# Four inversion operations a slot in every step, and the substitution's seven groups spread over the slots up to the one that needs them

## The chip, the cores and the metric
The kernel runs on one core of a Trainium2 chip. The metric is the device time of one execution in microseconds (us).

## The reference
The kernel computes one transformer block over x of 4 batches, 1024 positions and 128 features, with shifts, scales and gates from a conditioning vector. The attention has 16 heads of 8 features and is not the usual one. With P the causal softmax of a head, it solves a triangular system:
```python
probs = jax.nn.softmax(logits + causal_mask, axis=-1)
L = jnp.eye(s) - jnp.tril(probs, -1)
rhs = jnp.diagonal(probs, axis1=-2, axis2=-1)[..., None] * v
A = jax.scipy.linalg.solve_triangular(L, rhs, lower=True)
```
A, projected, gated and added to x, goes into a feed-forward part: a gated dense MLP and a mixture of 2048 one-row experts, of which each of 4 heads picks 8 by product keys.

## The kernel before
**Attention.** The 1024 positions are eight blocks of 128. A *step* `s_` is one block for two of the four batches, so there are 16 steps, and `block_of(s_)` is `s_ // 2`. The solution of a block needs that of the blocks above it (their weighted sums) and then a triangular solve inside the block. The exponentials are made of the transposed logits, in *chunks* of 8 tiles of 128x128 for one batch: in step `s_`, of block i, 2(i + 1) chunks a batch, two of them for the diagonal block.

**Slots.** Work is ordered by a list of 348 slots; a slot holds one chunk, or none in the ten slots behind the steps of blocks 0 to 2. In a slot TensorE makes the chunk's scores (L902, on the diagonal with the mask, L906) in the one bank `pb[1]`, ScalarE takes the exponential (L636), and a slot later TensorE makes the weighted sums (L939). Because the scores of all chunks use that bank, a chunk's scores wait for the exponential before them. Each engine has its own loop over the slots, in program order, with semaphores between.

**Maxima.** Ahead of a step its logits are made once the other way round (jobs "unit": L885, with the mask L890) for the row maxima, which VectorE takes (L1279), and when a batch's are complete, a job "turn" writes queries and maxima transposed (L866, L869), which ScalarE copies. The jobs for step `s_` are spread over the slots of step `s_ - 1`, one to two a slot, into two banks by turns: a job waits until the one two before it is reduced.

**The solve.** When the row sums of step ss are known (`sums_back`, L916, and ScalarE's copy L656), VectorE begins the inverse of the 32x32 diagonal tiles: `begin_inverse` makes reciprocals (L1307, L1308), GpSimd scales the tile by them (L551, L553), and then follow 62 operations, each dependent on the one before, 31 products (L1320) and 31 sums (L1325), of 31 to 256 elements a partition. `inv_at` says how many of them a slot has: the quota. In the loop over the slots a helper runs up to three of them before it waits for the maxima of the jobs in the second half of the slot; the rest follow behind. At the last of the 62 VectorE transposes the inverse (`turn_inverse`, L1333, `z_ready`). Then comes the substitution in seven *groups*, which alternate: `multiply_inverse` for a 32-row tile (64 matmuls, 32 columns in and 8 out, L960; ScalarE copies the result, L664), and `add_known` for the next (64 matmuls, L972; ScalarE's copy L672). Each group waits for ScalarE's copy of the one before. `groups_at` says in which slot each group stands, behind the slot's scores, jobs and weighted sums on TensorE.

The solution of step ss is needed in step ss + 2, by the weighted sums one slot behind slot `latest`. If block_of(ss + 1) is over 2, groups begin one slot behind the inverse's last and follow one a slot; those that would come after `latest` all stand in it. By the plan of before the inverses 7 to 14 have 21 slots each, of three operations. The groups of steps 6, 7 and 8 bunch in slots 146, 166 and 188, with 4, 5 and 4 groups in one slot.

The step 15 is solved behind the loop, among the first operations of the feed-forward part, which follows.

Of the kernel before, what the change touches and what calls it, by code (L numbers as in the profile page):

```python
# [70 lines left out]
def adaln_block(nc, x, wqkv, bqkv, wd, bd, wq, keys, down, up, wg, wu, wd2, cc, wmod, cst_in, out):  # L71
    ctx = ExitStack()
    with ctx:
# [172 lines left out]
        def block_of(s_):  # L246
            return s_ // 2
# [28 lines left out]
        def slot(s_, bb, n):  # L276
            return chunk_at.index(chunk(s_, bb, n))
# [92 lines left out]
        begin_at, begin_behind, inv_at, groups_at = {}, {}, {}, [[] for _ in range(LAST + 1)]  # L370

        def known_at(ss):

            return next(g_ for g_ in range(LAST) if (ss, 1) in back_at[g_]) + 1
        at = 0
        for ss in range(STEPS - 1):
            early = block_of(ss + 1) <= 2
            if early:
                begin_behind[known_at(ss)] = ss
                at = max(at, known_at(ss) + 1)  # L380
                quota = -(-NOPS // (known_at(ss + 1) + 1 - at))
            else:
                at = max(at, known_at(ss))
                begin_at[at] = ss
                quota = 3 if block_of(ss + 1) > 3 else 4
            left = NOPS
            while left:
                inv_at[at] = (ss, min(quota, left))
                left -= min(quota, left)
                at += 1  # L390
            latest = LAST if ss + 2 == STEPS else slot(ss + 2, 0, 2 * block_of(ss + 2))
            behind = 1 if block_of(ss + 1) > 2 else 0
            for k in range(7):
                groups_at[min(at + behind + k, latest)].append((ss, k))

        rT = pb[3][:, 0:512].rearrange("p (g n) -> p g n", g=4)
        solver = pb[3][:, 512:1024].rearrange("p (w b h d) -> p w b h d", w=2, b=2, h=H)
# [1159 lines left out]
```

## Time and profile before

| | us |
|---|---|
| median of 3 runs | 1949.51 |
| lowest and highest | 1944.8, 1950.9 |
| the profiled execution | 1949.32 |
| its span, first to last instruction | 1947.5 |
| TensorE matmuls busy | 1488.8 |
| VectorE busy | 1503.8 |
| ScalarE busy | 626.8 |
| mean granted TensorE clock | 0.794 |

In rows of the profile PE is TensorE (PEld its weight loads), DVE VectorE, ACT ScalarE, POOL GpSimd, SP SyncE. Times are from the span's start. A row of a timeline or of waits has the idle time ahead of the instruction in brackets, with what ended it. Busy times of TensorE are modelled and not a measure of its peak.

### The profile page before, as it was taken

How to read it: one execution, taken by the hardware profiler on the slowest of the kernel's cores; microseconds unless marked ns; L12 is line 12 of the kernel's file. 1: busy time of each engine (PE TensorE's matmuls, PEld its weight loads, DVE VectorE, ACT ScalarE, POOL GpSimd, SP SyncE). 2: the span in 40 equal slices, each digit the busy share in tenths (PEclk: the TensorE clock that was granted, in tenths of full speed). 3: DMA queues.
4: the chain of work that ended last, by engine and by line, in shares of the span. 5: the costliest groups of instructions: out<-in, count | busy, mean ns of one | idle time of the engine just before them, and what ended most of it. 6: DMA issues, size and time to landing. Idle time of an engine off the chain costs nothing.

```text
span 1947.5 us, 50215 instructions
## 1 busy us (share of the span) xinstructions
PE 1488.8 (76%) x22048; PEld 993.3 (51%) x22048; DVE 1503.8 (77%) x3595; ACT 626.8 (32%) x938; POOL 136.8 (7%) x137
## 2 busy tenths in 40 slices
PE   6665388878868777888987975778887797878776
PEld 4343155555545544554543543555656474646546
DVE  4982688878687687779688455789898989888896
ACT  2002133332443444444454462323131313232230
POOL 1000111111110110110101011000000000000000
PEclk9776667675887777677687695789899898989898
DMA  8469523220232022022021122000000000000000
GB/s 196 97 149 166 118 64 64 64 64 10 65 64 56 32 42 56 32 42 56 11 56 50 9 56 87 2 1 6 2 6 2 6 2 6 1 6 7 1 6 7
DMA packets 131422, 86.15 MB, mean 44 GB/s; under 512 B 100738, under 2 KB 118276, under 8 KB 126724
## 3 DMA queue, kind: packets, MB, share of 16 engines
q1 hardware_dynamic: 131204, 82.95, 19.2%
q8 instruction: 173, 2.83, 0.6%
q14 instruction: 45, 0.37, 0.1%
HBM read 31.54 MB, written 49.28 MB: 42 GB/s over the span
## 4 chain that ended last, share of the span: by engine, by line
DVE 44%; PE 41%; ACT 6%; issue 5%; POOL 1%; DMA 1%; SPq 1%; DVEq 0%; POOLq 0%; ACTq 0%
DVE mraw L1279 11%; DVE tb L1320 7%; DVE zb L1325 6%; PE pb L1047 5%; PE pb L960 4%; PE pb L939 4%; DVE iv L1379 3%; PE pb L1061 3%; PE pb L972 3%; PE pb L1072 3%; DVE sv L1372 3%; PE pb L902 3%; PE pb L885 2%; DVE r L1455 2%; DVE su L1466 2%
## 5 line engine op out<-in xcount | busy, mean ns | idle before, releaser
L1279 DVE TENSOR_REDUCE mraw<-pb 128x2 f32<-128x1024 f32 (+3 forms) x304 | 350.4, 1163 | 155.1 <-PE pb L890 113.9
L636 ACT ACTIVATE et<-pb 128x1024 f32<-128x1024 f32 x224 | 229.4, 1024 | 157.7 <-PE pb L902 156.7
L1320 DVE TENSOR_TENSOR tb<-cst,zb 128x31 f32<-128x31 f32 (+15 forms) x496 | 193.0, 389 | 72.3 <-POOL cst L553 59.7
L885 PE MATMUL pb<-kall,qa 64*128 64x512 bf16 (+3 forms) x768 | 142.6, 409 | 72.7 <-DVE mraw L1279 71.9
L1325 DVE TENSOR_TENSOR zb<-zb,tb 128x31 f32<-128x31 f32 (+15 forms) x496 | 181.6, 366 | 13.5
L939 PE MATMUL pb<-et,a_all 128*9 128x128 f32 x3584 | 178.0, 328 | 0.8 <-ACT rts L649 0.4
L1061 PE MATMUL pb<-r,hoty 128*128 128x64 bf16 x3072 | 122.8, 207 | 72.3 <-DVE r L1455 58.6
L902 PE MATMUL pb<-qm,kall 64*128 64x128 bf16 x2304 | 136.3, 249 | 38.5 <-ACT ed L636 18.0
L1061 PEld LDWEIGHTS pb<-r,hoty 128*128 128x128 bf16 x3072 | 116.9, 107 | 83.5 <-DVE r L1455 60.7
L1047 PE MATMUL pb<-h2T,down_s 128*128 128x512 f32 x256 | 131.9, 669 | 33.4 <-ACT su L720 33.4
L902 PEld LDWEIGHTS pb<-qm,kall 64*128 64x128 bf16 x2304 | 81.2, 106 | 101.4 <-issue 36.4
L1072 PE MATMUL pb<-up_s,su 128*128 128x128 f32 x1024 | 126.3, 279 | 0.0
L1072 PEld LDWEIGHTS pb<-up_s,su 128*128 128x128 f32 x1024 | 119.1, 193 | 0.0
L939 PEld LDWEIGHTS pb<-et,a_all 128*9 128x9 f32 x3584 | 87.7, 101 | 51.5 <-issue 28.0
L1455 DVE TENSOR_TENSOR r<-hotx,w 128x2048 bf16<-128x2048 bf16 x96 | 113.5, 1216 | 0.0
L1466 DVE TENSOR_TENSOR su<-su,pb 128x512 f32<-128x512 f32 x128 | 87.0, 680 | 30.2 <-PE pb L1061 29.4
L1047 PEld LDWEIGHTS pb<-h2T,down_s 128*128 128x128 f32 x256 | 45.5, 205 | 114.0 <-ACT su L720 98.8
L885 PEld LDWEIGHTS pb<-kall,qa 64*128 64x128 bf16 x768 | 36.6, 105 | 131.3 <-DVE mraw L1279 94.7
L636 ACT ACTIVATE ed<-pb 128x1024 f32<-128x1024 f32 x64 | 65.5, 1023 | 80.5 <-PE pb L906 80.5
L960 PEld LDWEIGHTS pb<-rr,vt 32*32 32x32 f32 x3072 | 80.4, 143 | 20.3 <-issue 20.2
L720 ACT ACTIVATE su<-pb 128x512 f32<-128x512 f32 x128 | 74.7, 596 | 48.6 <-PE pb L1047 48.5
L960 PE MATMUL pb<-rr,vt 32*32 32x8 f32 x3072 | 84.7, 192 | 6.8 <-ACT rr L672 6.0
(193 smaller groups left out, 2195.4 us busy)
## 6 DMA issues: line engine op xcount, KB each, us to landing
ed_d<-ed SPq DMA_DIRECT2D x32, 1024.0 KB, 4.6
cst<-ed_d SPq DMA_DIRECT2D x128, 64.0 KB, 4.8
qs_d<-qkp SPq DMA_DIRECT2D x48, 128.0 KB, 2.4
ks_d<-qkp SPq DMA_DIRECT2D x48, 128.0 KB, 2.4
qa<-qs_d SPq DMA_DIRECT2D x64, 96.0 KB, 2.6
kall<-ks_d SPq DMA_DIRECT2D x8, 672.0 KB, 21.8
xin<-L_attn_hidden_states SPq DMA_DIRECT2D x4, 512.0 KB, 9.4
kall<-onesk SPq DMA_DIRECT2D x2, 1024.0 KB, 18.1
```

The costliest lines, as they stand in the source:

```text
L636: nc.scalar.activation(dst, src, ACT.Exp, scale=SCALE).then_inc(s["exp_done"], 1)
L885: last = mm(place, qa[64 * hh:64 * hh + HALF, par, bb, g0 + m, :], kall[64 * hh:64 * hh + HALF, batch(s_, bb), g0 + m, c0:c0 + w], start=m ...
L902: last = mm(to[:, k * P:(k + 1) * P], kall[64 * hh:64 * hh + HALF, batch(s_, bb), g2, j * P:(j + 1) * P], qm[64 * hh:64 * hh + HALF, par, ...
L939: last = mm(rT[32 * q:32 * q + HD + 1, h // 4, :], lhs, rhs, start=(s_, bb, q) not in started, stop=True, skip_group_check=True)
L960: last = mm(px[tile_of(c, h % 2), bb, h, :], vt[rows, bb * H + h, :], right, start=True, stop=True, skip_group_check=True)
L1047: mm(pb[0][:, (c % 2) * 512:(c % 2) * 512 + 512], down_s[:, c, :], hx, start=True, stop=True).then_inc(s["su_ps"], 1)
L1061: last = mm(spread_w(q)[:, j].rearrange("p c g -> p (c g)"), hoty[:, n % 2, at, :], r4[:, part, n % 2, at, :, :].rearrange("p c g -> p (c ...
L1072: last = mm(acc(i)[:, t, :], su[:, c, t, :], up_s[:, c, :], start=False, stop=True, skip_group_check=True)
L1279: V.reduce_max(mraw[:, bb, :, g0:g0 + count, c0 // 512], unit_bank(k)[:, :].rearrange("p (e n) -> p e n", e=2)[:, :, 0:count * w].rearrang ...
L1320: V.tensor_tensor(tb[:, 0:u, 0:w], xb[:, par, j:j + 1, u:].broadcast_to([P, u, w]), zb[:, par, 0:u, j:j + 1].broadcast_to([P, u, w]), ALU. ...
L1325: V.tensor_tensor(zb[:, par, 0:u, u:], zb[:, par, 0:u, u:], tb[:, 0:u, 0:w], ALU.add).then_inc(s["dve"], 1)
L1455: V.tensor_tensor(r4[:, part, m % 2, :, :, :], hotx[:, :, :, :], w4[:, part, mine, :].unsqueeze(2).broadcast_to(shape), ALU.mult).then_inc ...
```

## The change
The quota is four operations in every step from which it was three (steps 7 to 14), so that these inverses have 16 slots and not 21. Where block_of(ss + 2) is over 2 (steps 4 to 14), the seven groups are no longer put one a slot from the inverse's end on, but spread evenly from there to `latest`; never closer than one a slot, unless they reach `latest`.
```diff
-                quota = 3 if block_of(ss + 1) > 3 else 4
+                quota = 4
...
             latest = LAST if ss + 2 == STEPS else slot(ss + 2, 0, 2 * block_of(ss + 2))
             behind = 1 if block_of(ss + 1) > 2 else 0
+            room = max(latest - at - behind, 0) if block_of(ss + 2) > 2 else 0
             for k in range(7):
-                groups_at[min(at + behind + k, latest)].append((ss, k))
+                groups_at[min(at + behind + max(k, k * room // 6), latest)].append((ss, k))
```
Some of the slots that come out of it, with the inverse's first and last slot and those of its groups:

| step | before: inverse | groups | after: inverse | groups |
|---|---|---|---|---|
| 4 | 79-99 | 100 to 106 | 79-99 | 100, 102, 104, 106, 108, 110, 112 |
| 5 | 100-115 | 117 to 123 | 100-115 | 117, 118, 120, 122, 124, 126, 128 |
| 6 | 126-141 | 143, 144, 145, 146 (4) | as before | as before |
| 7 | 142-162 | 164, 165, 166 (5) | 142-157 | 159 to 164, 166 |
| 8 | 163-183 | 185, 186, 187, 188 (4) | 162-177 | 179, 180, 182, 183, 185, 186, 188 |
| 9 | 184-204 | 206 to 212 | 182-197 | 199, 201, 203, 205, 207, 209, 212 |
| 10 | 206-226 | 228 to 234 | 206-221 | 223, 225, 228, 230, 233, 235, 238 |
| 11 | 230-250 | 252 to 258 | 230-245 | 247, 250, 253, 256, 259, 262, 266 |
| 12 | 258-278 | 280 to 286 | 258-273 | 275, 278, 282, 285, 289, 292, 296 |
| 13 | 286-306 | 308 to 314 | 286-301 | 303, 307, 311, 315, 319, 323, 328 |
| 14 | 318-338 | 340 to 346 | 318-333 | 335, 337, 339, 341, 343, 345, 348 |

## Rows read from the trace of the kernel before

**Rows 1.** The page, the chain that ended last, share by engine
```profile
DVE 44%; PE 41%; ACT 6%; issue 5%; POOL 1%; DMA 1%; SPq 1%; DVEq 0%; POOLq 0%; ACTq 0%
```
**Rows 2.** Windows, seven inverse stretches without groups: length, busy (count), granted clock, DMA
```profile
1029.00:1078.00 49.00, 36.53 (x538) 18.26 (x538) 45.22 (x87) 21.00 (x23) 4.85 (x5) 0.79 0.27 55
sum 276.60, PE 214.00 PEld 113.33 DVE 260.07 ACT 133.14 POOL 8.90; mean PE 30.57 PEld 16.19 DVE 37.15 ACT 19.02 POOL 1.27
```
**Rows 3.** VectorE's waits, 574.7 to 1118: releaser, us, times, longest
```profile
DVE mraw L1279 <- PE pb L890: 65.5, 26, 12.0
DVE mraw L1279 <- PE pb L885: 34.3, 18, 6.6
DVE tb L1320 <- POOL cst L553: 19.8, 7, 2.8
DVE rdn L1307 <- ACT rsb L656: 8.2, 1, 8.2
```
**Rows 4.** Windows between the begins of inverses 7 to 14, seven, summed
```profile
sum 543.30, PE 442.83 PEld 275.75 DVE 400.83 ACT 236.89 POOL 56.41; mean PE 63.26 PEld 39.39 DVE 57.26 ACT 33.84 POOL 8.06
```
**Rows 5.** VectorE by line, 574.7 to 1118: busy, mean ns, idle before
```profile
L1279 DVE TENSOR_REDUCE mraw<-pb 128x2 f32<-128x1024 f32 (+3 forms) x194 | 225.2, 1175 | 100.2 <-PE pb L890 65.5 <-PE pb L885 34.3
L1320 DVE TENSOR_TENSOR tb<-cst,zb 128x31 f32<-128x31 f32 (+15 forms) x217 | 84.2, 388 | 24.7 <-POOL cst L553 19.8
L1325 DVE TENSOR_TENSOR zb<-zb,tb 128x31 f32<-128x31 f32 (+15 forms) x217 | 79.9, 368 | 5.3
```
**Rows 6.** Windows of five stretches with groups (PE, PEld, DVE, ACT, POOL, clock)
```profile
856.00:888.00 32.00, 32.00 (x692) 22.76 (x686) 18.00 (x28) 13.89 (x26) 7.96 (x8) 0.50 0.06 15
928.00:956.00 28.00, 28.00 (x592) 20.04 (x590) 9.72 (x18) 13.00 (x24) 3.90 (x4) 0.51 0.08 17
1007.00:1028.00 21.00, 20.34 (x664) 15.13 (x664) 11.07 (x16) 12.85 (x26) 2.15 (x2) 0.92 0.01 4
1082.00:1110.00 28.00, 28.00 (x646) 20.11 (x635) 9.75 (x13) 10.98 (x21) 0.00 (x0) 0.51 0.01 3
1157.00:1175.70 18.70, 18.18 (x592) 14.24 (x586) 0.00 (x0) 11.01 (x22) 0.00 (x0) 0.69 0.02 5
```
**Rows 7.** Timeline, a slot with a group in 1082 to 1110
```profile
1096.90 1.02 ACT L636 ACTIVATE et<-pb 128x1024 f32<-128x1024 f32 x1
...
1097.59 1.23 DVE L1279 TENSOR_REDUCE mraw<-pb 128x2 f32<-128x1024 f32 x1 [2.70 <-PE pb L890]
1098.46 1.88 PE L960 MATMUL pb<-rr,vt 32*32 32x8 f32 x64
...
1100.98 1.02 ACT L636 ACTIVATE et<-pb 128x1024 f32<-128x1024 f32 x1
```
**Rows 8.** Timeline, a slot with a group in 1007 to 1028
```profile
1019.24 1.18 PE L960 MATMUL pb<-rr,vt 32*32 32x8 f32 x64
...
1020.36 0.39 PE L885 MATMUL pb<-kall,qa 64*128 64x512 bf16 x2
...
1020.58 0.39 PE L902 MATMUL pb<-qm,kall 64*128 64x128 bf16 x8
...
1020.90 0.62 PE L939 MATMUL pb<-et,a_all 128*9 128x128 f32 x16
```
**Rows 9.** Timeline, exponentials of successive slots at an inverse's end
```profile
1074.39 1.02 ACT L636 ACTIVATE et<-pb 128x1024 f32<-128x1024 f32 x1 [0.49 <-PE pb L902]
...
1075.91 1.02 ACT L636 ACTIVATE et<-pb 128x1024 f32<-128x1024 f32 x1 [0.49 <-PE pb L902]
```
**Rows 10.** Timeline of VectorE, first maximum behind slot 146's four groups
```profile
601.87 1.23 DVE L1279 TENSOR_REDUCE mraw<-pb 128x8 f32<-128x1024 f32 x1 [10.22 <-PE pb L890]
```
**Rows 11.** Timeline, an inverse's first operation
```profile
525.13 0.55 DVE L1320 TENSOR_TENSOR tb<-cst,zb 128x31 f32<-128x31 f32 x1 [2.82 <-POOL cst L553]
```
**Rows 12.** Timeline, the turning of queries at a step's end, and the next maximum
```profile
854.77 1.04 PE L869 MATMUL pb<-identb,mx 128*128 128x128 bf16 x8 [3.78 <-DVE esub L1299]
...
857.79 1.23 DVE L1279 TENSOR_REDUCE mraw<-pb 128x2 f32<-128x1024 f32 x1 [3.08 <-PE pb L885]
```

## Prediction
> **What bounds the kernel now.** I read the page first. Its chain of the work that ended last is split between VectorE, 44%, and TensorE, 41% [rows 1], so neither total says what a change is worth; it has to be read from the stage that is changed. That stage is the attention loop, and in it above all the inverses 7 to 13, whose quota and groups move. Next I took the windows of seven stretches of that loop in which VectorE works at an inverse with three operations a slot and no group is issued. Their sum has VectorE busy for 260.07 of 276.60 us, 94%, TensorE for 214 [rows 2]. So there VectorE is the bound already; the rest is mostly the few hundredths between its instructions.
>
> Then the windows from one inverse's begin to the next, steps 7 to 13: 543.3 us, VectorE busy 400.83 [rows 4]. The waits of VectorE in the same stretch [rows 3] say where the difference is: 65.5 + 34.3 = 99.8 us for TensorE's maximum logits, 19.8 us for GpSimd at the seven begins (2.8 us each), 8.2 us once for row sums. What is left, 14.7 us, is gaps. The 99.8 us are what can be won. They lie where the substitution runs: 56 groups, 1.78 us of waiting a group, all told. (Step here means the step whose inverse or solution it is.) The windows of single group stretches show why [rows 6]: in three of the five TensorE is granted 0.50 to 0.51, its lower level of 1.2 GHz, and in 1082 to 1110 VectorE works 9.75 of 28 us; in 1007 to 1028 as many groups ran at 0.92.
>
> **The prices.** A slot with a group at the lower level lasts 4.08 us, from one exponential to the next, of which the group is 1.88 [rows 7]. Without the group that is 2.2. At the upper level (2.4 GHz) the group takes 1.18; with scores 0.39, maxima 0.39 and weighted sums 0.62 the slot is 2.6 us [rows 8]. A slot with neither group nor inverse would last 1.52, as the slots do in which VectorE has only the inverse's smallest operations [rows 9]: it is ScalarE's exponential (1.02) and the scores that follow one another. VectorE needs 1.23 us for one maximum [rows 7], and a slot brings little more than one. So in a slot without inverse VectorE waits, upper and lower level: with a group 1.35 and 2.85, without 0.3 and 1.0.
>
> **Four operations a slot.** No instruction is added. An inverse has 31 products and 31 sums of 0.388 and 0.368 us [rows 5]; sixteen slots take it in place of twenty-one in steps 7 to 14. Since VectorE is the bound in those slots, four operations (4 x 0.42 with gaps, about 1.7) and a maximum (1.2) make the slot 2.9 us and not 2.5: the inverse as such gains nothing, lower bound zero, upper bound zero. What it does is to make slots without an inverse: 158 to 161, 178 to 181, 198 to 205, 222 to 229, 246 to 257, 274 to 285 and 302 to 317, 64 where there were 29. In them TensorE and ScalarE are the bound and VectorE waits, which is a cost. The fourth operation stands behind the maximum where the helper runs three ahead of it; what is queued behind it is the next slot's maximum, and TensorE waits for that only two jobs later.
>
> **The groups.** Each moved group takes 64 matmuls with their weight loads and two ScalarE copies with it, no DMA. SyncE's and GpSimd's own orders stay; what they wait for from VectorE, the turned inverse, comes up to five slots earlier. The last group stands at the slot before the sums that need the solution, and between the two lie the next scores and a job, which cover the copies of about 0.6 us. By the plan 24 groups of steps 7 to 13 come into slots without inverse (3, 2, 4, 3, 4, 4, 4), 22 of them into the next inverse's slots, two to four apart; those of step 6 keep their slots 143 to 146, and three of step 13 come into the last step.
>
> The terms of VectorE's waiting for maxima, with h for the share of those slots that runs at the lower level:
> - Step 6's bunch stays: four groups in one slot, and VectorE idle for 10.22 us [rows 10]. I take 10.2.
> - 24 groups without cover: 24 x (1.35 + 1.5 h) = 32.4 + 36 h.
> - 40 plain slots, of which seven directly behind an inverse are free, since VectorE is still behind there: 33 x (0.3 + 0.7 h) = 9.9 + 23.1 h.
> - 22 groups among inverse slots: covered by the 2.9 us of VectorE if TensorE is at its upper level (2.6), and at the begin by the 2.82 us for which VectorE waits for GpSimd anyway [rows 11]; else 4.08 - 2.9 = 1.2. Ends 0 and 1.2 x 22 = 26; I take 0.3 each, 6.6, since most stand at the begin.
> - The turning of the queries behind the last maximum, which drains VectorE's chain into TensorE (3.78 us of waiting) and then leaves VectorE 3.08 us without logits [rows 12]: it lies outside an inverse in seven places now, the last with no maxima behind it, so 6 x 3 = 18.
> Sum 77.1 + 59.1 h, against 99.8.
>
> For h the rows give 0.15 (0.92 granted) to 1 (0.50) in group stretches [rows 6]. From the group-free stretches comes 0.42 for the one shown, 0.79 granted [rows 2], and less for the six others. A group every two to four slots is nearer to a group-free stretch than to a bunch; I take 0.3. That makes 94.8, a gain of 5.0 us.
>
> Outside that stretch: in the last step the stretch of the seven groups is 18.7 us long [rows 6], 18.7 - 7 x 1.52 = 8.1 above plain slots; now ten stand in that step, thinned, at 0.39 + 0.62 + 1.18 - 1.52 = 0.7 each (scores, sums and group, no maxima) with gaps, 0.75: 7.5, a gain of 0.6. Of step 5's seven groups two come under the next begin's wait for GpSimd, 2 x 1.35 = 2.7. Step 4's three late groups move from empty slots under an inverse: between 0 and 2, taken as 0. Together 3.3. The profiled execution took 1949.32 us (span 1947.5), practically the median of 1949.51. 1949.3 - 5.0 - 3.3 = **1941 us**, the forecast.
>
> At two points the Trainium skill would have it otherwise. The group row is 64 matmuls in 1.18 us, 18 ns each [rows 8]. By the Trainium skill (TensorE: Matmul & The Clock Gate, section "Wait — 56ns, not 53.3ns?") no matmul starts less than about 25 ns behind the one before, so that the group would be 1.6 us, an estimate from that page, and 24 uncovered groups would cost 10 us more: 1951. The trace disagrees with it for these 32-row tiles, and the row is used.
>
> **Rivals.**
> 1. *The clock stays low in the thinned slots* (slower). The place is the 57 uncovered slots that the terms count; the price 59.1 us for all of them. For it: TensorE was busy 28.00 of 28.00 us in 1082 to 1110 and still had 0.51 [rows 6], so density of work alone does not hold the upper level, and the longer inverse slots leave TensorE more idle ahead of them. Against it: 1007 to 1028. It decides from h = 0.44 on; at h = 0.75 the time is 1949.3 + (77.1 + 44.3 - 99.8) - 3.3 = 1968. Chance 0.26.
> 2. *What is given is taken* (no change): h between 0.34 and 0.54. The bunches go, but 64 slots without inverse leave VectorE as idle as the bunches did: 1949. For it: VectorE's work of 400.83 us is the same, and the slots are only paired otherwise. Chance 0.24.
> 3. *The clock stays high*: h = 0, the covered groups free: 10.2 + 32.4 + 9.9 + 18 = 70.5, a gain of 29.3 + 3.3, 1917. For it: group stretches at 0.92; against: three of five at half. Chance 0.12. The Trainium skill (same page, section "What's actually happening") has it that activity releases the throttle; by that rule it is this case. The row of 1082 to 1110 speaks against the rule.
> 4. *The fourth operation holds TensorE* at the fourteen turnings of the queries, 0.42 each, 6 us, and the gain is not there: 1949.3 + 6 = 1955. Against it: the maxima, not the operations behind them, release TensorE. Chance 0.06.
> The forecast's own case, h between 0.1 and 0.34, has 0.32.
>
> **Numbers.** What a measurement of this kernel can tell from no change is about 0.3%, 6 us. Faster by more: 0.32 + 0.12 = 0.44. Within: 0.24. Slower: 0.26 + 0.06 = 0.32. The range takes in both ends of h but the farthest: 1920 (short of rival 3's end) to 1968 (rival 1 at three quarters). The forecast's own range is 1929 to 1943.
>
> **What would show it.** Right, if VectorE's waits for maximum logits in the stretch between the begins of inverses 7 and 14 come to 85 to 100 us and not to 120; if no VectorE wait of 10 us is left but step 6's; if group-free slots without inverse follow one another at 1.5 to 1.7 us; if the granted clock of 274 to 285's stretch is above 0.8; if inverse slots stay at 90% or more of VectorE. Wrong, if the groups thinned by plain slots still stand at 4 us and 0.5, if VectorE waits in inverse slots with groups (more than 1 us a group), or if TensorE waits for the turned inverse ahead of a first group, which is counted as nothing.

## The result, and the profile after

The changed kernel takes 1934.1 us (median of 8 runs, 1925.2 to 1941.5); the kernel before, in 8 runs of its own, 1948.5 (1939.7 to 1952.3). The ratio is 0.993, with a 95% interval from 0.990 to 0.9959: faster, by more than the 0.3% that can be told from no change. The forecast was 1941, with a range from 1920 to 1968 that holds the time. The profiled execution took 1935.81 us, its span 1934.0 where before had 1947.5.

Line numbers of the changed kernel are one higher than before's behind the edit. The chain by engine first, from the page; it says as little as before [rows 1].
```profile
DVE 42%; PE 42%; ACT 6%; issue 5%; POOL 1%; DMA 1%; SPq 1%; DVEq 0%; POOLq 0%; ACTq 0%
```
VectorE's waits between the begins of inverses 7 and 14 (575.6 to 1094.7; line waited for and releaser, us, times, longest), which answer to [rows 3]:
```profile
DVE mraw L1280 <- PE pb L886: 43.2, 19, 4.9
DVE mraw L1280 <- PE pb L891: 33.8, 27, 9.1
DVE tb L1321 <- POOL cst L554: 19.8, 7, 2.8
DVE rdn L1308 <- ACT rsb L657: 7.1, 1, 7.1
```
The waits for maximum logits are 43.2 + 33.8 = 77.0 us where they were 99.8, and the stretch has become about as much shorter: 518.9 us for 540.9. The windows of this stretch, one for each inverse and summed, and VectorE's lines in it (columns as in [rows 4, 5]), show that VectorE's work is what it was, 400.9 us for 400.8:
```profile
sum 518.90, PE 414.07 PEld 255.53 DVE 400.92 ACT 234.24 POOL 55.81; mean PE 59.15 PEld 36.50 DVE 57.27 ACT 33.46 POOL 7.97
```
```profile
L1280 DVE TENSOR_REDUCE mraw<-pb 128x2 f32<-128x1024 f32 (+3 forms) x194 | 226.1, 1177 | 77.5 <-PE pb L886 43.2 <-PE pb L891 33.8
L1321 DVE TENSOR_TENSOR tb<-cst,zb 128x31 f32<-128x31 f32 (+15 forms) x217 | 84.9, 391 | 25.0 <-POOL cst L554 19.8
L1326 DVE TENSOR_TENSOR zb<-zb,tb 128x31 f32<-128x31 f32 (+15 forms) x217 | 79.5, 366 | 5.4
```
Six stretches of inverse slots without groups, now with four operations each (one of the six, and the sum), answer to [rows 2]:
```profile
967.00:988.00 21.00, 14.61 (x222) 7.43 (x214) 20.11 (x44) 9.23 (x11) 0.00 (x0) 0.92 0.41 114
...
sum 120.00, PE 88.49 PEld 46.25 DVE 113.59 ACT 56.94 POOL 0.00; mean PE 14.75 PEld 7.71 DVE 18.93 ACT 9.49 POOL 0.00
```
VectorE is busy for 113.59 of 120 us, 95%. Stretches with groups, in slots without an inverse, answer to [rows 6] (length; busy and count of PE, PEld, DVE, ACT, POOL; then the granted clock):
```profile
632.60:651.40 18.80, 15.24 (x304) 11.29 (x306) 7.28 (x11) 6.75 (x13) 0.00 (x0) 0.57 0.10 23
703.30:724.00 20.70, 18.08 (x336) 12.48 (x338) 7.85 (x13) 7.61 (x14) 3.10 (x3) 0.51 0.09 21
...
842.00:864.00 22.00, 17.88 (x420) 11.03 (x420) 13.29 (x18) 10.38 (x17) 0.00 (x0) 0.84 0.07 17
914.00:941.00 27.00, 23.48 (x608) 15.12 (x606) 17.91 (x21) 16.30 (x24) 0.00 (x0) 0.94 0.16 24
988.00:1016.00 28.00, 25.37 (x638) 15.86 (x631) 20.95 (x25) 17.03 (x26) 0.06 (x1) 0.94 0.18 12
1062.00:1091.00 29.00, 25.42 (x683) 16.33 (x682) 18.27 (x20) 17.51 (x25) 0.00 (x0) 1.00 0.30 40
```
The first two are those of steps 7 and 8, whose groups still follow one another closely, at 0.57 and 0.51. In the last three, steps 11 to 13 with groups three or four slots apart, TensorE has 0.94 to 1.00. A slot with a group there, from one exponential (L637) to the next, and the plain slot behind it, in the timeline (start, length, instruction, idle time ahead in brackets), answer to [rows 7 to 9]:
```profile
1071.64 1.02 ACT L637 ACTIVATE et<-pb 128x1024 f32<-128x1024 f32 x1 [0.49 <-PE pb L903]
1072.09 1.18 PE L973 MATMUL pb<-a_all,ed 64*32 64x8 f32 x64
1073.20 0.39 PE L886 MATMUL pb<-kall,qa 64*128 64x512 bf16 x2
...
1074.18 1.02 ACT L637 ACTIVATE et<-pb 128x1024 f32<-128x1024 f32 x1 [0.30 <-PE pb L903]
...
1075.70 1.02 ACT L637 ACTIVATE et<-pb 128x1024 f32<-128x1024 f32 x1 [0.49 <-PE pb L903]
```
2.54 us with the group and 1.52 without; the prediction had 2.6 and 1.52 at the upper level. VectorE's longest waits that are left, in the same view: the first stands behind step 6's bunch [rows 10], the others in slots 159 to 161, where three groups of step 7 and a turning of the queries meet at the lower level:
```profile
602.21 1.23 DVE L1280 TENSOR_REDUCE mraw<-pb 128x8 f32<-128x1024 f32 x1 [9.14 <-PE pb L891]
...
640.99 1.23 DVE L1280 TENSOR_REDUCE mraw<-pb 128x2 f32<-128x1024 f32 x1 [4.88 <-PE pb L886]
644.31 1.23 DVE L1280 TENSOR_REDUCE mraw<-pb 128x2 f32<-128x1024 f32 x1 [2.10 <-PE pb L886]
649.91 2.36 DVE L1280 TENSOR_REDUCE mraw<-pb 128x2 f32<-128x1024 f32 x2 [4.37 <-PE pb L886]
```
Part of the gain is lost behind the stretch: from the begin of inverse 14 to the end the kernel takes 839.5 us (1934.0 - 1094.5) where it took 831.1 (1947.5 - 1116.4). Most of it is the last step of the loop, 69.1 us for 63.3. Its windows, up to the first of step 14's groups and from it:
```profile
1091.50:1131.90 40.40, 30.27 (x648) 18.84 (x652) 27.03 (x65) 22.62 (x29) 7.99 (x8) 0.81 0.20 60
1131.90:1161.00 29.10, 25.44 (x732) 18.05 (x726) 0.00 (x0) 15.76 (x25) 0.00 (x0) 0.73 0.19 20
```
And four exponentials in it: the slot from 1142.94 to 1144.66 is plain, the next one has a group.
```profile
1142.94 1.02 ACT L637 ACTIVATE et<-pb 128x1024 f32<-128x1024 f32 x1
1144.66 1.02 ACT L637 ACTIVATE et<-pb 128x1024 f32<-128x1024 f32 x1 [0.70 <-PE pb L903]
...
1147.89 1.02 ACT L637 ACTIVATE et<-pb 128x1024 f32<-128x1024 f32 x1
1149.62 1.02 ACT L637 ACTIVATE et<-pb 128x1024 f32<-128x1024 f32 x1 [0.70 <-PE pb L903]
```
1.72 us plain and 3.23 with a group: here TensorE is at its lower level. Step 14's seven groups stand two slots apart, the last three; three of the seven ran at 0.50 and four at 0.91 to 1.00, where two of the slots took 2.26 and 2.28 us. The loss lies ahead of them. From the step's first exponential to that of slot 335, before's window first:
```profile
1112.27:1146.96 34.69, 22.83 (x452) 13.14 (x450) 25.59 (x65) 21.12 (x23) 7.99 (x8) 0.94 0.16 62
```
```profile
1090.45:1130.85 40.40, 29.34 (x633) 18.05 (x632) 27.03 (x65) 22.65 (x31) 7.99 (x8) 0.82 0.16 57
```
That is 5.7 us more, with three groups of step 13 in it; from there to the last exponential it is 27.8 us for 27.7.

### The profile page after: what moved, and what is told of

It reads as the page before. It is cut to its first block, busy times and chain, and to the rows that moved or that the text cites. A ratio compares the mean times of both kernels' runs of the same rounds, so it can differ in the third digit from the quotient of the medians.

```text
span 1934.0 us, 50215 instructions
## 1 busy us (share of the span) xinstructions
PE 1475.6 (76%) x22048; PEld 984.0 (51%) x22048; DVE 1505.2 (78%) x3595; ACT 626.8 (32%) x938; POOL 136.9 (7%) x137
## 4 chain that ended last, share of the span: by engine, by line
DVE 42%; PE 42%; ACT 6%; issue 5%; POOL 1%; DMA 1%; SPq 1%; DVEq 0%; POOLq 0%; ACTq 0%
DVE mraw L1280 10%; DVE tb L1321 7%; DVE zb L1326 6%; PE pb L1048 5%; PE pb L961 4%; PE pb L1073 4%; PE pb L940 3%; PE pb L1062 3%; PE pb L973 3%; DVE iv L1380 3%; PE pb L903 3%; ACT et L637 2%; DVE sv L1373 2%; PE pb L886 2%; DVE r L1456 2%
## 5 line engine op out<-in xcount | busy, mean ns | idle before, releaser
L637 ACT ACTIVATE et<-pb 128x1024 f32<-128x1024 f32 x224 | 229.4, 1024 | 155.3 <-PE pb L903 154.0
L886 PE MATMUL pb<-kall,qa 64*128 64x512 bf16 (+3 forms) x768 | 141.6, 407 | 71.4 <-DVE mraw L1280 70.1
L1326 DVE TENSOR_TENSOR zb<-zb,tb 128x31 f32<-128x31 f32 (+15 forms) x496 | 182.3, 368 | 13.6
L1062 PE MATMUL pb<-r,hoty 128*128 128x64 bf16 x3072 | 126.7, 209 | 69.1 <-DVE r L1456 56.9
L940 PE MATMUL pb<-et,a_all 128*9 128x128 f32 x3584 | 173.0, 321 | 2.0 <-issue 1.0
L1062 PEld LDWEIGHTS pb<-r,hoty 128*128 128x128 bf16 x3072 | 120.5, 109 | 80.4 <-DVE r L1456 59.1
L903 PEld LDWEIGHTS pb<-qm,kall 64*128 64x128 bf16 x2304 | 82.4, 107 | 101.1 <-ACT et L637 35.7
L1467 DVE TENSOR_TENSOR su<-su,pb 128x512 f32<-128x512 f32 x128 | 87.2, 681 | 30.2 <-PE pb L1062 29.4
L637 ACT ACTIVATE ed<-pb 128x1024 f32<-128x1024 f32 x64 | 65.5, 1024 | 81.1 <-PE pb L907 81.1
L721 ACT ACTIVATE su<-pb 128x512 f32<-128x512 f32 x128 | 74.7, 596 | 48.9 <-PE pb L1048 48.8
L870 PE MATMUL pb<-identb,mx 128*128 128x128 bf16 x256 | 25.0, 255 | 79.4 <-DVE esub L1300 79.4
L665 ACT ACTIVATE a_all<-pb 32x128 f32<-32x128 f32 x128 | 35.6, 278 | 153.1 <-PE pb L961 151.5
## 6 DMA issues: line engine op xcount, KB each, us to landing
qs_d<-qkp SPq DMA_DIRECT2D x48, 128.0 KB, 2.4
ks_d<-qkp SPq DMA_DIRECT2D x48, 128.0 KB, 2.4
kall<-ks_d SPq DMA_DIRECT2D x8, 672.0 KB, 22.6
```

The source lines that it names most:

```text
L637: nc.scalar.activation(dst, src, ACT.Exp, scale=SCALE).then_inc(s["exp_done"], 1)
L886: last = mm(place, qa[64 * hh:64 * hh + HALF, par, bb, g0 + m, :], kall[64 * hh:64 * hh + HALF, batch(s_, bb), g0 + m, c0:c0 + w], start=m ...
L903: last = mm(to[:, k * P:(k + 1) * P], kall[64 * hh:64 * hh + HALF, batch(s_, bb), g2, j * P:(j + 1) * P], qm[64 * hh:64 * hh + HALF, par, ...
L940: last = mm(rT[32 * q:32 * q + HD + 1, h // 4, :], lhs, rhs, start=(s_, bb, q) not in started, stop=True, skip_group_check=True)
L1062: last = mm(spread_w(q)[:, j].rearrange("p c g -> p (c g)"), hoty[:, n % 2, at, :], r4[:, part, n % 2, at, :, :].rearrange("p c g -> p (c ...
L1326: V.tensor_tensor(zb[:, par, 0:u, u:], zb[:, par, 0:u, u:], tb[:, 0:u, 0:w], ALU.add).then_inc(s["dve"], 1)
```

## The experiments

Three theories went on record. *Clock theory*: groups that stand apart keep TensorE at its upper level. *Cover theory*: groups that stand late stand beside the next inverse's operations, and cost nothing there since VectorE is the bound. *Quota theory*: the earlier inverse is the gain. The last three columns of the table are read from the profiles: by how much the loop's steps 7 and 8, its steps 9 to 14, and its last step are longer than in the first profile of the kernel before (a step from its first exponential to the next step's, the last one to the end of its last; inverse 7 runs in the loop's step 8, the next one in the next). "Waits" are VectorE's for maximum logits between the begins of inverses 7 and 14, all in us.

| kernel | median | ratio to before, 95% | waits | steps 7, 8 | 9 to 14 | last |
|---|---|---|---|---|---|---|
| before, once more | 1954.3 (one run) | | 97.4 | +1.8 | -4.0 | +0.2 |
| changed | 1934.1 | 0.993 [0.990, 0.9959] | 77.0 | +7.4 | -28.6 | +5.8 |
| changed, once more | 1925.6 (one run) | | 73.8 | +7.6 | -32.0 | +8.0 |
| quota alone | 1983.6 | 1.0171 [1.0132, 1.021] | 116.5 | +8.6 | +9.6 | +6.5 |
| spread alone | 1924.9 | 0.9875 [0.9843, 0.9906] | 74.1 | +0.7 | -29.1 | +5.6 |
| three in steps 7 and 8 | 1927.4 | 0.9887 [0.9856, 0.9919] | 71.8 | +1.5 | -28.8 | +5.7 |
| spread, uncovered | 1960.4 | 1.0061 [1.0038, 1.0085] | 107.6 | +8.0 | +0.1 | +6.0 |
| dense, covered | 1930.9 | 0.9886 [0.9866, 0.9906] | 66.9 | +9.2 | -39.6 | +15.3 |
| three, covered | 1935.5 | 0.9916 [0.9898, 0.9934] | 69.5 | +3.3 | -33.9 | +16.0 |
| last step as before | 1933.5 | 0.9898 [0.9879, 0.9917] | 85.0 | +2.2 | -15.6 | +2.8 |
| covered to step 12 | 1931.3 | 0.9912 [0.988, 0.9943] | 79.7 | +1.3 | -22.6 | +9.5 |
| the same, no bunch | 1919.1 | 0.9871 [0.9833, 0.9908] | 64.9 | -1.3 | -30.2 | +5.7 |
| before, last step spread | 1950.0 (one run) | | 92.0 | +1.9 | -9.7 | +2.9 |

**What one profile can tell.** Two of the runs are the two kernels once more.

> The kernel before, unchanged, profiled once more, for the spread of its parts from one execution to the next. If the last step takes 63 us again, then the 6 us that all others lose there come of their orders; if it takes 69 us, the first profile was fast there by chance. Steps 12 to 14 with their groups one a slot should take 74, 79 and 93 us as in the first profile, within some 3 us.

> The changed kernel, profiled once more, for the spread of its parts. If the last step's loss is of its order, that step is 69 us again (66 or less if it was chance); VectorE's waits for maximum logits between the begins of inverses 7 and 14 within 5 us of 77.0; step 8 of the loop 6 to 7 us longer than before, steps 12 and 14 shorter by 5 us or more.

The kernel before has its last step again at 63.6 us (its steps 12 to 14 took 79.1, 78.6 and 93.5; the first profile has 82.4 for step 12, and not the 74 of the expectation), and the changed one has its at 71.4: that loss belongs to the order. The second profile of the changed kernel has its other parts as expected (waits 73.8, the loop's step 8 longer by 7.1, steps 12 and 14 shorter by 9.2 and 12.4). But the same order of instructions does not take the same time in each execution. The loop's step 6 took 47.4 us in the first profile of before and 53.1 in the second, with VectorE and ScalarE busy as long; the clock differs, and with it TensorE's busy time. The windows, of the first and of the second:
```profile
468.40:515.80 47.40, 42.00 (x932) 25.21 (x930) 33.76 (x60) 23.18 (x37) 0.00 (x0) 0.82 0.25 67
```
```profile
469.50:522.60 53.10, 48.06 (x930) 29.39 (x930) 33.84 (x60) 23.26 (x36) 0.00 (x0) 0.68 0.22 61
```
Over the loop's steps 9 to 14, whose order is that of before in three of the profiles, the spread is 9.7 us. Smaller differences over these steps between single profiles are not read below. That one kernel's clock rises at other moments in other executions is what the Trainium skill states for the start of a kernel (TensorE: Matmul & The Clock Gate, section "What's actually happening"); these two rows show the like in the middle of one, with 5.7 us between them.

**Quota and spread apart.** The quota alone, the spread alone, and the change with three operations in steps 7 and 8:
```diff
 quota only
-            room = max(latest - at - behind, 0) if block_of(ss + 2) > 2 else 0
+            room = 0
 spread only
-                quota = 4
+                quota = 3 if block_of(ss + 1) > 3 else 4
 three in steps 7 and 8
-                quota = 4
+                quota = 3 if block_of(ss + 1) == 4 else 4
```


> Four operations a slot in all steps, the groups one a slot from the inverse's end on as before. The clock theory (the gain comes from group slots that stand apart, so that TensorE keeps its upper level): about 46 groups of steps 7 to 13 now stand in a row in slots without inverse, granted clock there 0.5 to 0.6, VectorE's waits for maxima between the begins of inverses 7 and 14 at 110 to 150 us in place of 77, time 1950 to 1985. The cover theory (the gain comes from late groups that stand beside inverse operations): slower too, 1945 to 1965, but with a granted clock in the group stretches as in the changed kernel, over 0.9. The quota theory (the inverse that is done earlier is the gain): 1934, as the changed kernel.

> Three operations a slot as before, the groups spread over the room that this leaves (steps 10 to 13 have it; steps 7 to 9 are as before). The clock theory: steps 10 to 13 gain nearly what they gain in the changed kernel, some 15 to 25 us, waits for maxima 75 to 85 us, granted clock over 0.85 in the group stretches; time 1925 to 1938. The cover theory: the same sign, since 16 of 28 groups of these steps then stand beside an inverse, 10 to 15 us, 1935 to 1940. The quota theory: no gain, 1949.

> The changed kernel with three operations a slot in steps 7 and 8 alone, so that these two have their bunches in slots 166 and 188 again. Steps 8 and 9 of the loop together were 6 us longer in the changed kernel than before. If the slots without inverse are the price there (granted 0.5 to 0.57, groups in a row), the time is 6 us lower than the changed kernel's, 1928. If the bunches are worse than that, and the 6 us came from elsewhere, 1934 to 1945.

VectorE's waits over the same stretch, of the quota alone and of the spread alone:
```profile
DVE mraw L1280 <- PE pb L886: 61.6, 23, 5.4
DVE mraw L1280 <- PE pb L891: 54.9, 29, 9.1
```
```profile
DVE mraw L1280 <- PE pb L891: 51.5, 24, 12.0
DVE mraw L1280 <- PE pb L886: 22.6, 14, 4.4
```
The quota theory falls. Alone the quota makes the kernel 1.7% slower: 116.5 us of waits, 17 more than before, in the 64 slots that it leaves without an inverse and in which 41 of the 49 groups of steps 7 to 13 now stand. (Its profile is of the fastest of its six runs, 1968.5; the median is 1983.6, within the clock theory's forecast and above the cover theory's.) The spread alone has the whole gain, 0.9875; its 1924.9 us are just below the clock theory's forecast, and 10 below the cover theory's. With the spread, four operations in steps 9 to 14 change nothing that these profiles show (-28.6, -28.8, -29.1 in the table), and in steps 7 and 8 they cost some 5 us: the loop's step 8, which has inverse 7 in fewer slots, is 6.8 us longer, and its steps 9 and 10, in which two bunches are taken apart, are 0.8 and 0.5 shorter. The wait of 12.0 that the spread alone still has is one of those bunches; it is cheaper than the slots that replace it.

**Cover and clock apart.** In the changed kernel the late groups are both apart and covered. Two kernels are to separate that for steps 9 to 13: spread, but ended before the next inverse begins (steps 9 and 10 then have no room, and stand one a slot); and one a slot, but begun with it.
```diff
 spread, uncovered
+            if ss >= 9 and ss < 14:
+                room = min(room, known_at(ss + 1) - 1 - at - behind)
 dense, covered
+            if 9 <= ss < 14:
+                at = max(at, known_at(ss + 1) - behind)
-            room = max(latest - at - behind, 0) if block_of(ss + 2) > 2 else 0
+            room = max(latest - at - behind, 0) if not 9 <= ss < 14 and block_of(ss + 2) > 2 else 0
```


> The changed kernel with the groups of steps 9 to 13 ended ahead of the next begin: none beside the next inverse, one to two slots apart (steps 9 and 10 in a row). The cover theory: 16 groups lose their cover, at 1.35 us or more each: 22 us or more, 1955 or more, at whatever clock. The clock theory: steps 11 to 13, two slots apart, hold the upper level and lose 9 x 1.35 = 12 us less what the next inverse's slots gain; steps 9 and 10 fall to 0.5 to 0.6: 1940 to 1955. If neither cover nor distance counts: 1934.

> The changed kernel, but the seven groups of steps 9 to 13 follow one a slot from the slot in which the next inverse begins (206, 230, 258, 286, 318), so that they are dense and all of them stand beside inverse operations. It is the counterpart of the kernel in which they were spread and ended before that slot (1960). Cover theory: VectorE has 2.9 us of work in such a slot, a group slot at full clock is 2.7, so no group of steps 9 to 12 costs anything; against the changed kernel the 14 groups that it has in slots without inverse (3 or 4 in each of steps 9 to 12) are saved, 14 x 1.15 = 16 us: about 1918, waits for maximum logits between the begins of inverses 7 and 14 about 60 us. Clock theory: seven groups one a slot bring TensorE to its lower level, group slots at 3.7 to 4.1 us beside 2.9 of VectorE, about 1 us each for 28 groups and 3 us in the slots behind them: about the changed kernel's 1934 plus 10, and a granted clock near 0.5 in these stretches.

The first lost all of the gain (1.0061; its 1960.4 us are within the cover theory's forecast and above the clock theory's), the second kept it (0.9886). One stretch of each, with each kernel's own line numbers: the window, and VectorE's timeline inside it. In the spread, uncovered kernel, with six groups of step 13:
```profile
1085.00:1115.00 30.00, 27.07 (x807) 18.23 (x806) 18.05 (x20) 18.90 (x30) 0.00 (x0) 1.00 0.28 33
```
```profile
1101.41 1.23 DVE L1282 TENSOR_REDUCE mraw<-pb 128x2 f32<-128x1024 f32 x1 [0.29 <-PE pb L893]
1103.71 1.23 DVE L1282 TENSOR_REDUCE mraw<-pb 128x2 f32<-128x1024 f32 x1 [1.08 <-PE pb L893]
1105.50 1.23 DVE L1282 TENSOR_REDUCE mraw<-pb 128x2 f32<-128x1024 f32 x1 [0.56 <-PE pb L893]
```
In the dense, covered one, with all seven of step 12:
```profile
1005.00:1031.00 26.00, 26.00 (x622) 18.78 (x620) 20.06 (x38) 11.20 (x22) 7.95 (x8) 0.51 0.01 3
```
```profile
1015.72 1.22 DVE L1282 TENSOR_REDUCE mraw<-pb 128x2 f32<-128x1024 f32 x1
1016.85 0.31 DVE L1328 TENSOR_TENSOR zb<-zb,tb 128x156 f32<-128x156 f32 x1
...
1018.23 1.22 DVE L1282 TENSOR_REDUCE mraw<-pb 128x2 f32<-128x1024 f32 x1
...
1021.23 1.23 DVE L1282 TENSOR_REDUCE mraw<-pb 128x2 f32<-128x1024 f32 x1 [0.28 <-PE pb L888]
```
At the full clock, uncovered, VectorE is busy for 18.05 of 30.00 us, 60%, and waits 8.9 us for maxima. At half the clock, covered, it is busy for 20.06 of 26.00, 77%, and waits 2.4 us for them: while TensorE takes 3.6 to 4.1 us for such a slot, VectorE has the inverse to work on.

Whole stretches of slots say how far that goes. Each is timed from the exponential of its first slot to that of its last; behind the time stands how many of the groups named had a granted clock under 0.7 ("low").

| kernel | slots 198 to 238, 14 groups of steps 9, 10 | 246 to 302, 14 of steps 11, 12 | 302 to 335, 7 of step 13 |
|---|---|---|---|
| before | 128.0, 12 low | 154.0, 5 low | 80.5, 7 low |
| before, once more | 127.8, 13 | 151.5, 3 | 80.5, 7 |
| changed | 127.1, 6 | 148.1, 3 | 70.4, 1 |
| changed, once more | 125.8, 5 | 148.1, 3 | 69.3, 1 |
| quota alone (one a slot, uncovered) | 145.6, 11 | 155.7, 0 | 75.8, 4 |
| spread, uncovered | 145.7, 13 | 156.1, 0 | 68.8, 0 |
| dense, covered | 125.0, 12 | 145.9, 10 | 72.7, 6 |

In the changed kernel the last of step 10's groups stands in slot 238, just outside; in before inverse 13 still runs in slots 302 to 306. The last three kernels and the changed one have the same inverse slots. Windows of the second stretch (spread, uncovered; then dense, covered) and of the third (quota alone; then spread, uncovered):
```profile
926.98:1083.04 156.06, 127.53 (x2492) 70.75 (x2490) 121.63 (x211) 72.50 (x97) 15.96 (x16) 0.77 0.13 29
```
```profile
907.14:1053.02 145.88, 123.60 (x2488) 74.36 (x2490) 121.53 (x209) 72.07 (x97) 15.92 (x16) 0.80 0.14 31
```
```profile
1086.54:1162.37 75.83, 58.17 (x1312) 37.63 (x1316) 47.20 (x86) 40.50 (x55) 7.98 (x8) 0.84 0.21 52
```
```profile
1083.04:1151.82 68.78, 54.20 (x1312) 34.06 (x1316) 46.93 (x87) 40.54 (x55) 8.00 (x8) 0.90 0.24 58
```
In the first two stretches cover decides. In the first the groups stand one a slot and are mostly low in the last three kernels, and where they are covered it is 20.7 us shorter. In the second none of the uncovered groups is low and ten of the covered ones are, and yet covered is 10.2 us shorter. Slot by slot: the twelve slots 246 to 257 take 29.8 us with the seven groups of step 11 and 22.2 without them; the sixteen of the next inverse, 258 to 273, take 49.3 us without these groups and 49.7 with them. For step 12 it is 31.2 and 25.2, then 45.8 and 48.8. Distance without cover is worth nothing there: 155.7 us one a slot and 156.1 apart, no group low in either.

In the third stretch it is the other way round. No slot of it has both an inverse and maxima in these kernels, so nothing can cover, and the groups gain by distance, with the level: none of the seven is low where they are spread and uncovered, four with the quota alone, and the stretch is 7.0 us shorter. So cover is what makes the groups of steps 9 to 12 cheap, and distance those of step 13.

The clock theory's forecast for the dense kernel was right about the clock (0.50 to 0.64 in its five stretches) and wrong about the time. The cover theory's forecast, 1918 and 60 us of waits, missed too: measured were 1930.9 and 66.9. The last step took 15.3 us more than before, 9.5 more than in the changed kernel, since all seven groups of step 13 now stand in it, six of them at 3.1 to 3.3 us a slot; and at the lower level a covered slot is longer than VectorE's 2.9 after all.

**The last step.**
```diff
 last step as before (quota as before)
+            if ss == 13:
+                room = known_at(14) - 3 - at - behind
+            if ss == 14:
+                room = 0
 before, last step spread
+            room = max(latest - at - behind, 0) if ss == 14 else 0
...
-                groups_at[min(at + behind + k, latest)].append((ss, k))
+                groups_at[min(at + behind + max(k, k * room // 6), latest)].append((ss, k))
```


> The spread with the quota as before (1925), but in the last step everything as in the kernel before: step 14's groups one a slot from 340, and step 13's ended at 315 so that none is in the last step. The last step took about 6 us longer in every kernel so far than in the one profile of the kernel before. If the groups there are the cause: the last step is back at 63 us and the time at about 1921. If the one profile of before had a fast last step by chance: 69 us again, and 1925 to 1928.

> The kernel before with step 14's groups alone spread (340 to 348), all else as before. If the spread of these groups makes the last step slow: 66 to 69 us where both profiles of the kernel before have 63.3 and 63.6. If it is the part of step 13's groups that came into that step: 63 to 64 us.

With the last step's order back to before's it took 66.2 us, between the two forecasts, and the kernel 1933.5, slower than both: the groups of step 13, kept out of the last step, stood nearly one a slot in the step before it, at 3.9 to 4.1 us a slot and uncovered, and the 14.5 us which the spread gains there came down to 0.4. The spread of step 14's groups alone gave 66.4, as the forecast for that spread as the cause had it; but 2.7 of its 2.9 us lie ahead of slot 340, where its order is still that of before, so the spread of these groups is not what costs. What stands there of step 13 does: from the step's first exponential to slot 335 the kernels without a group of step 13 in it take 34.7 (before, twice), 36.3, 36.5 and 37.1 us, the one with one group 37.8, those with three 39.3 to 40.4, with four 39.2, 40.1 and 43.5, with all seven 47.8 and 50.8. In the step ahead the same groups gain more than that. How the 3 us by which kernels without such a group differ come about is open.

**Versions put together.** Quota as before, and the groups of the steps named begun with the next inverse; then step 6 with six operations, so that its bunch goes.
```diff
 three, covered (steps 9 to 13); covered to step 12 (9 to 12, and step 14 one a slot)
+            if 9 <= ss < 14:
+                at = max(at, known_at(ss + 1) - behind)
-                quota = 4
+                quota = 3 if block_of(ss + 1) > 3 else 4
 no bunch
+                quota = 3 if block_of(ss + 1) > 3 else 6 if ss == 6 else 4
```


> The spread with the quota as before (three in steps 7 to 14; 1925), but the groups of steps 9 to 13 begin no earlier than the slot of the next inverse's begin and are spread from there to the slot that needs the solution. Cover theory: eight groups of steps 10 to 12 that stood in slots without inverse are now covered, and three of step 13 come into the last step, where nothing covers them more than before: 8 x 1.15 = 9 us, about 1916. Clock theory: the groups are closer by a third (seven in nine slots, not in eleven to twenty-one), so group stretches at about 0.5: 1935 or more.

> Quota as before (three in steps 7 to 14). Groups of steps 9 to 12 spread from the slot of the next inverse's begin to the slot that needs the solution, step 13's spread from its own inverse's end as in the spread alone, step 14's one a slot as in the kernel before. It joins the best parts of the runs so far, per step against before: 3 us in step 10, 10 in step 12, 3 in step 13, 14 in step 14, 4 in step 6, less a loss of 3 in the last step and some 3 behind it. Cover theory: 1949 less 29, about 1920, at least as fast as the spread alone. Clock theory: its groups of steps 10 to 12 are closer than in the spread alone, so slower than that, 1930.

> The same kernel with six operations a slot in step 6, so that its inverse ends at 136 and its groups stand in 138 to 146, none two to a slot. Cover theory: the four groups in one slot held VectorE for 10.2 us once; one a slot without cover each group holds it 1.2 to 1.35 us and the plain slots between a little, so the bunch costs as much as what takes its place: 0 to 3 us slower than the kernel beside it. Clock theory: a bunch of small matmuls is the worst for the clock; 5 to 10 us faster.

The first came out where the clock theory had it, 20 us above the cover theory's 1916. Half of that lies in the last step (16.0 for the spread alone's 5.6); its steps 9 to 14 are 5 us shorter than with the spread alone, less than profiles differ by, so whether cover saves there what the cover theory gave it (9 us) stays open. The second should by the cover theory have been as fast as the spread alone, and came out at the clock theory's 1930. Its span is 10.5 us longer than that of the spread alone, 6.5 in steps 9 to 14 and 3.9 in the last, neither more than profiles of one order differ by. The third is at 0.9871, and its median 12.2 us below that of the second, more than even the clock theory's 5 to 10. But without the bunch steps 7 and 8 take only 2.6 us less than with it; the other 10 us between the two spans (1916.7 and 1929.7) lie in steps whose order is the same, and why they differ is not shown. The intervals of the spread alone, of dense and covered, and of the third overlap: the best found is some 1.2% faster than before, and which of the three is best is not settled.

## Why the prediction was right, and where it missed

- **VectorE is the bound in inverse slots, and its waits are what can be won.** Right: work as before, waits 77.0 for 99.8, the stretch shorter by 22.0. The waits are below the 85 to 100 that the prediction named as its sign.
- **Four operations gain nothing and make slots without an inverse, which cost.** Right, and shown by the quota alone. Missed was that taking the bunches of steps 7 and 8 apart does not pay: of before's 99.8 us, 34 stood behind the three bunches and 9.6 of these are left, and in place of the 24 of steps 7 and 8 came 21 in slots 160, 161, 180 and 181, of the kind shown.
- **The sum 77.1 + 59.1 h, with h = 0.3.** The term that was mis-sized is that of the groups. VectorE's waits of after, by the slot to which the job waited for belongs: 9.6 behind step 6's bunch (taken 10.2), 19.4 in plain slots (taken 16.8), 24.8 for the two maxima behind each turning (taken 18), none in slots with inverse and group (taken 6.6), 19.6 in uncovered group slots (taken 43.2), and 3.6 in other inverse slots. The share itself was near: 6 of the 24 uncovered groups ran at 0.50 and two at 0.63 and 0.79, all of them in steps 7 to 10; in steps 10 to 13, 13 of 15 had the upper level. What was too dear is the price of a group: the first groups of steps 11 and 12 fell where VectorE was still behind with the inverse and had no wait at all, which I gave only to plain slots, and others share their wait with a turning, which is counted there.
- **22 covered groups at 0.3 each.** Too dear: none of the waits is in their slots, although seven of the thirteen such groups from slot 206 on ran at the lower level. This is the cover, which decides in steps 9 to 12; the prediction had its sign and priced it as one term among five.
- **The step that failed: the last step, a gain of 0.6.** It lost 5.8 us (8.0 in the second profile). I priced ten thinned groups at the upper level, 0.75 each. The three of step 13 made their part of the step 5.7 us longer (4.8 in the second profile), 1.9 each if all of it is put to them. Step 14's took as long two slots apart as before's one a slot (27.8 us for 27.7; 30.9 in the second profile), as three of the seven ran at the lower level, five in the second profile; there two slots are 3.23 + 1.72 for twice 1.52, 1.9 a group. VectorE has no maxima there that could cover anything.
- **Step 5, a gain of 2.7.** The loop's step 6 became shorter by 4.4. It differs by 5.7 between two profiles of before, so one profile would not do; but in all ten profiles with this spread it is 2.8 to 5.6 shorter than in the first of before, and in the three others without it 0.1 to 5.8 longer. The gain is there, and larger.
- **No wait of 10 us but step 6's; plain slots; clock above 0.8 in the stretch of slots 274 to 285.** Waits: 9.1 the longest. Plain slots: 25 of 31 from slot 206 on at the upper level; the middle one is 1.6 long and the mean 1.95, above the 1.5 to 1.7 given, since slots with turnings are among them. Clock: 0.94.
- **TensorE never waits for the turned inverse.** Twice it did, 2.8 us together, ahead of the first groups of steps 11 and 12; the cost was counted as nothing, and the prediction named such a wait as a sign of being wrong.
- **Rivals.** Rival 3, h = 0, was nearest in its waits (70.5) and too far in its time (1917): of the 19 us to the profiled execution 7.3 lie in the stretch and 6.4 in the last step, which it took for a gain too. Its rule, that activity releases the throttle (the Trainium skill, TensorE: Matmul & The Clock Gate, section "What's actually happening"), does not order the rows here: TensorE was busy for 26.00 of 26.00 us at 0.51 in the dense, covered kernel, and for 25.42 of 29.00 at 1.00 in the changed one. Rivals 1 and 4 did not come; rival 2, no change, is outside the interval.

The forecast of 1941 was near because errors of opposite sign partly met. In the profiled execution, 5.2 us below it: 17.0 us of gain too little in the stretch (5.0 for 22.0), and against it 9.0 behind it (6.4 for the last step, 2.6 in what follows), and 2.8 ahead of it, where the start of the loop came 3.6 us later. That they met is luck.

## What to carry to other kernels

Small work that one engine must do is cheapest where another engine already is the bound: beside two inverses 14 groups, ten of them at half the clock, took 3.4 us more than these slots without them, and at the full clock 13.6 in the slots ahead. Where nothing covers such work, its own speed counts, and here it was spacing that gave it (68.8 us for 75.8). Finishing a chain earlier is worth nothing by itself; it pays only if what the chain occupied was the bound, and here it made slots in which nothing covers. Price the end of a schedule on its own, since what covers in the middle is missing there.

## What the runs showed of the hardware

The same 64-matmul groups, one a slot, ran at either level: step 5's last four at 1.00 in one profile of the kernel before and at 0.50 (the last 0.82) in the other, in the same order, with 5.7 us between the two. In the quota-alone kernel the seven groups of step 11, one a slot, ran at 1.00 with slots of 2.4 to 2.9 us, and those of step 13 fell to 0.50 with 3.6 to 4.7. Distance between groups made the upper level more frequent, not certain: in the last step of the changed kernel three of seven groups two slots apart ran at 0.50, and five in its second profile.
